# Four pieces of work moved ahead of stage borders, and another way to spread the norms' inverses

## The diff under test

- Layer 0: the value products and the centring of the input, until now the first work of the attention's block, are done inside the projection's block, in two new PSUM banks. The first pack's query part is loaded once the query stores have landed, before the key part. The projection's semaphores are given back after its block.
- Norms: the inverse is first laid on the diagonals of four 128 x 128 blocks (`diagonal`, VectorE, 512 columns), and one matmul with constant weights spreads it for each group. TensorE spreads group 0 before it sums group 3, and VectorE scales group 0 before it inverts group 3.
- Layer 0's routing: the first chunk's rows are stored and loaded by column group, with semaphores of their own.
- Layer 1's projection: another order of the work on all engines (the two query halves of groups 0 and 1 ahead of the keys), query loads issued once query stores have landed, then key loads.
- Layer 1's experts: routing products, high and low part of X and the split of expert 0's weights move into the norm's block; the weights are loaded first.

```diff
+    def __init__(self, nc):
+        self.nc, self.taken = nc, []
+    def __call__(self, name):
+        self.taken.append(self.nc.alloc_semaphore(name))
+        return self.taken[-1]
+    def give_back(self):
+        self.nc.clear_and_free_semaphores(self.taken)
...
         tok, heads = slice(b * S, (b + 1) * S), slice(q * HQ, (q + 1) * HQ)
         got = self.pack_loaded[s]
+        if q == 0:
+            sp.wait_ge(self.q_stored[b], self.Q_STORES)
         for r in range(NPART):
             rows = slice(r, PAIRS, NPART)
             sp.dma_start(self.QP[s][rows], self.QS[heads, :, :, tok].rearrange("h i d t -> (i d) h t")).then_inc(got, 16)
+        if q == 0:
+            sp.wait_ge(self.stored[b], self.STORES)
+        for r in range(NPART):
+            rows = slice(r, PAIRS, NPART)
             sp.dma_start(self.KP[s][rows], self.KS[heads, r:r + 3, :, tok].rearrange("h i d t -> (i d) h t")).then_inc(got, 16)
...
                     shared.store_norms(sp, g)
-                sp.wait_ge(consts_loaded, len(consts) * 16)
-                sp.wait_ge(shared.stored[0], shared.STORES)
                 shared.load(sp, 0)
...
+                def values(g):
+                    if g == 0:
+                        pe.wait_ge(shared.ahead_loaded, 32)
+                    if g >= 2:
+                        pe.wait_ge(v_kept, g - 1)
+                    for t in range(GW // P):
+                        at = g * GW + t * P
+                        last = nc.tensor.matmul(psV[g % 2][:, t * P:(t + 1) * P], X[:, at:at + P], shared.WV[:], start=True, stop=True)
+                    last.then_inc(v_ready, 1)
+                def centre_input(g):
+                    if g == 0:
+                        pe.wait_ge(consts_loaded, len(consts) * 16)
+                    pe.wait_ge(v_kept, NG + g - 1)
+                    nc.tensor.matmul(psV[g % 2][:], consts["centre"][:], X[:, grp(g)], start=True, stop=True).then_inc(v_ready, 1)
                 project(0)
...
+                for g in range(NG):
+                    centre_input(g)
             @block.scalar
             def _(act):
+                def keep_values(g):
+                    act.wait_ge(v_ready, g + 1)
+                    nc.scalar.activation(shared.V[:, g * (GW // P):(g + 1) * (GW // P)].rearrange("p n c -> p (n c)"), psV[g % 2][:], ACT.Copy)\
+                        .then_inc(v_kept, 1)
                 for g in range(NG):
                     for m, ps in enumerate((psQ, psK)):
...
                         act.wait_ge(rest_done, g * 2 + m + 1)
                         nc.scalar.activation(part[:, m, 1, grp(g)], rest[:, m, grp(g)], ACT.Copy).then_inc(part2, 1)
+                    if g == 2:
+                        keep_values(0)
+                for g in range(1, NG):
+                    keep_values(g)
+                for g in range(NG):
+                    act.wait_ge(v_ready, NG + g + 1)
+                    nc.scalar.activation(X[:, grp(g)], psV[g % 2][:], ACT.Copy).then_inc(v_kept, 1)
             @block.vector
...
+        shared.passing.give_back()
...
-                pe.wait_ge(shared.ahead_loaded, 32)
-                for b in range(B):
-                    values(b)
-                for b in range(B):
-                    centre_input(b)
                 pe.wait_ge(shared.ones_loaded, 64)
...
             def _(act):
-                for b in range(B):
-                    act.wait_ge(ring_filled, b + 1)
-                    nc.scalar.activation(V[:, b * KB:(b + 1) * KB].rearrange("p n c -> p (n c)"), ring[b][:], ACT.Copy).then_inc(ring_read, 1)
-                for b in range(B):
-                    act.wait_ge(ring_filled, B + b + 1)
-                    nc.scalar.activation(X[:, b * S:(b + 1) * S], ring[(B + b) % RING][:], ACT.Copy).then_inc(ring_read, 1)
                 act.wait_ge(gamma_ready, 3)
...
+    def diagonal(self, dve, g):
+        dve.wait_ge(self.inv, self.base + g + 1)
+        blocks = self.Q[g][:].rearrange("p (t c) -> p t c", c=P)
+        self.nc.vector.scalar_tensor_tensor(blocks, self.consts["ident"][:].unsqueeze(1).to_broadcast([P, GW // P, P]), float(P),
+                                            self.inv_of[:, g].unsqueeze(2).to_broadcast([P, GW // P, P]), ALU.mult, ALU.mult)\
+            .then_inc(self.diagonals, 1)
     def spread_inverse(self, pe, g):
-        pe.wait_ge(self.inv, self.base + g + 1)
-        for t in range(GW // P):
-            last = self.nc.tensor.matmul(self.S[g][:, t * P:(t + 1) * P], self.inv_of[:, g, t:t + 1].to_broadcast([P, P]),
-                                         self.consts["ident"][:], start=True, stop=True)
-        last.then_inc(self.spread, 1)
+        pe.wait_ge(self.diagonals, self.base + g + 1)
+        self.nc.tensor.matmul(self.S[g][:], self.consts["mean_of"][:].to_broadcast([P, P]), self.Q[g][:], start=True, stop=True)\
+            .then_inc(self.spread, 1)
+    def variances_and_spreads(self, pe):
+        for g in range(NG - 1):
+            self.variance(pe, g)
+        self.spread_inverse(pe, 0)
+        self.variance(pe, NG - 1)
+        for g in range(1, NG):
+            self.spread_inverse(pe, g)
+    def diagonals_and_scales(self, dve):
+        for g in range(NG - 1):
+            self.invert(dve, g)
+            self.diagonal(dve, g)
+        self.rescale(dve, 0)
+        self.invert(dve, NG - 1)
+        self.diagonal(dve, NG - 1)
+        for g in range(1, NG):
+            self.rescale(dve, g)
     def rescale(self, dve, g):
...
-                sp.wait_ge(stored, 16 * NG)
-                for c in range(CHS, CHS + NR):
+                    sp.dma_start(routing[:, grp(g)], RT[:, grp(g)]).then_inc(stored[g], 16)
+                for g in range(NG):
+                    sp.wait_ge(stored[g], 16)
+                    for e, p0, p1 in segments(CHS):
+                        sp.dma_start(ROUTE[CHS % NR][p0:p1, grp(g)], routing[e, grp(g)].partition_broadcast(p1 - p0))\
+                            .then_inc(first_rows[g], 16)
+                for c in range(CHS + 1, CHS + NR):
                     load_route(c)
                 for n in range(FIRST_WEIGHED, N + LAG):
...
                     dve.wait_ge(mul_done, n + 1)
-                    if g == 0:
+                    if c == CHS:
+                        dve.wait_ge(first_rows[g], 16 * len(list(segments(c))))
+                    elif g == 0:
...
+                        store(g, w, 1, first_stored[w // 2])
+                sp.wait_ge(first_stored[0], 2 * NV * 16)
                 for g in range(2):
-                    for w in range(NV):
-                        for i, written in enumerate((part1, part2)):
-                            sp.wait_ge(written, g * NV + w + 1)
-                            store(g, w, i, first_stored)
-                sp.wait_ge(first_stored, 2 * NV * 2 * 16)
+                    mp.load_q_group(sp, 0, g, mp.first_loaded[g])
+                sp.wait_ge(first_stored[1], 2 * NV * 16)
                 for g in range(2):
-                    mp.load_first(sp, g)
+                    mp.load_k_group(sp, 0, g, mp.first_loaded[g])
             @block.tensor
             def _(pe):
                 pe.wait_ge(loaded, 16 * (len(W) + 1))
-                def first(g):
+                def kv_product(g):
                     xg = X[:, grp(g)]
...
+                kv_product(0)
+                q_product(0)
+                kv_product(1)
+                lat_product(0)
+                q_product(1)
+                k_product(0)
+                lat_product(1)
+                k_product(1)
+                kv_product(2)
+                q_product(2)
+                kv_product(3)
+                q_product(3)
+                pe.wait_ge(cor_loaded, 32)
+                keep_busy(psV, 4)
+                lat_product(2)
+                pe.wait_ge(ones_set, 1)
+                values(0)
+                k_product(2)
+                lat_product(3)
+                values(1)
+                pe.wait_ge(val_done, count(1, 3))
+                keep_busy(psK[1], 3)
+                k_product(3)
...
+                first_part(0, 0)
+                first_part(0, 1)
+                copy_kv(1)
+                copy_lat(0)
+                second_part(0, 0)
+                first_part(1, 0)
+                second_part(0, 1)
+                first_part(1, 1)
+                copy_lat(1)
+                second_part(1, 0)
+                first_part(0, 2)
+                second_part(1, 1)
+                first_part(0, 3)
+                second_part(0, 2)
+                first_part(1, 2)
+                second_part(0, 3)
+                first_part(1, 3)
+                copy_kv(2)
+                second_part(1, 2)
+                second_part(1, 3)
+                copy_kv(3)
+                for w in range(2):
+                    first_part(2, w)
+                copy_lat(2)
+                for w in range(2):
+                    first_part(3, w)
+                keep_values(0)
```

(122 more changed lines are left out.)

234 lines of the change are left out of this document (103 added, 131 removed).

## The computation

```python
x = L0_attn_q
x = layernorm(x + L0_attn(x))   # exp(-gamma*scale*max(|q|^2 - 2qk + |k|^2, 0)), kept where key > query, times v, then Wo
x = layernorm(x + L0_ffn(x))    # 64 experts of width 88, sigmoid routing, top 8 in 4 of 8 groups, and one shared MLP
x = layernorm(x + L1_attn(x))   # q = x@W_q; latent = (x@W_k + x@W_v)@W_down; k, v = latent@W_up_k, latent@W_up_v
                                # scores * exp(-0.01*|i-j|), softmax, times v, then W_o
x = layernorm(x + L1_ffn(x))    # 8 experts of width 512, tanh gelu, softmax routing, top 2, and one shared expert
# layernorm(x) = (x - mean) / sqrt(var + 1e-5) over the 128 features
```

## Where the time went without the edit

| | |
|---|---|
| median of three runs | 1330.66 us |
| profiled execution | 1337.09 us, its span 1335.2 us |
| TensorE, VectorE, ScalarE, GpSimd busy in the span | 95%, 81%, 68%, 32% |
| layer 0's attention: its first product starts at | 31.42 us |
| scaling of the norms (`rescale`, first and last start) | 214.7 to 218.9, 631.5 to 635.5, 1092.6 to 1096.5, 1327.5 to 1331.7 us |
| layer 1: projection's first product, attention's first scores | 636.74 us, 670.47 us |
| layer 1's experts: first routing product, first product of an expert | 1097.71 us, 1103.30 us |

### Profiler output for the unedited kernel

One profiled execution on the slowest core, in us unless ns is written; L12 is line 12 of the kernel. 1 busy time (PEld: TensorE's weight loads), 2 busy tenths in 40 slices (PEclk: granted clock), 3 DMA queues, 4 the chain that ended last, 5 costly groups with the idle time before them and its releaser, 6 DMA issues. The chain is left out here.

```text
span 1335.2 us, 21183 instructions
## 1 busy us (share of the span) xinstructions
PE 1271.2 (95%) x7366; PEld 717.4 (54%) x7366; DVE 1088.0 (81%) x1754; ACT 914.5 (68%) x1546; POOL 425.2 (32%) x913
## 2 busy tenths in 40 slices
PE   5999998899999999999999999999999999999998
PEld 1322227678787878787322322332232266777777
DVE  5588874779999999997687889888888547788886
ACT  4899984356665656564527888888888847677774
POOL 4477773102121222120532532452253222213110
PEclk8899998999999999998998999999999988999998
DMA  5423200177766777663265554334332010121200
GB/s 151 128 65 82 81 8 27 51 160 168 154 162 156 160 161 168 151 150 121 79 152 105 151 142 130 99 87 120 96 98 50 22 34 32 66 95 48 95 32 32
DMA packets 69956, 135.80 MB, mean 102 GB/s; under 512 B 13000, under 2 KB 44297, under 8 KB 63049
## 3 DMA queue, kind: packets, MB, share of 16 engines
q1 hardware_dynamic: 68696, 133.40, 39.7%
q10 hardware_dynamic: 1152, 1.05, 0.2%
HBM read 116.93 MB, written 16.29 MB: 100 GB/s over the span
## 5 line engine op out<-in xcount | busy, mean ns | idle before, releaser
L1778 ACT ACTIVATE a_PR<-n1a_C 128x512 f32<-128x512 f32 x576 | 299.5, 602 | 83.0 <-PE n1a_C L1684 82.8
L1793 DVE CUSTOM_DVE_ANT_0 OC_last<-a_mring,a_COR 128x1024 bf16<-128x1024 f32 x256 | 302.9, 1219 | 45.8 <-PE a_mring L1651 45.3
L1621 POOL TENSOR_SCALAR_AFFINE_SELECT a_PR<-a_PR 128x128 f32<-128x128 f32 x512 | 136.2, 296 | 253.9 <-ACT a_PR L1778 253.4
L981 ACT ACTIVATE e_HH<-e_T 128x512 fp32r<-128x512 f32 x176 | 110.9, 633 | 126.1 <-DVE e_T L1021 123.4
L1684 PE MATMUL n1a_C<-a_QP,a_KP 74*128 74x512 bf16 (+3 forms) x768 | 177.0, 333 | 4.7 <-ACT a_PR L1778 3.5
L893 POOL TENSOR_TENSOR e_HL<-e_T,e_HH 128x512 fp32r<-128x512 f32 x43 | 69.6, 1619 | 292.8 <-ACT e_HH L981 292.8
L1703 PE MATMUL n1a_C<-a_PR,a_V 128*9 128x512 f32 (+3 forms) x1536 | 152.2, 492 | 0.0
L459 DVE TENSOR_SCALAR a_PR<-a_PR,a_lo,a_hi 128x1024 f32<-128x1024 f32 (+1 forms) x160 | 118.5, 764 | 36.4 <-ACT a_PR L433 36.2
L1684 PEld LDWEIGHTS n1a_C<-a_QP,a_KP 74*128 74x128 bf16 x768 | 56.9, 98 | 160.0 <-ACT a_PR L1778 120.0
L2094 DVE TENSOR_TENSOR e_HL<-e_GL,e_HH 128x512 fp32r<-128x512 f32 x144 | 109.5, 764 | 38.1 <-ACT e_HH L2057 34.4
L1013 DVE TENSOR_TENSOR e_T<-e_SG,e_psU 128x512 f32<-128x512 f32 x184 | 125.2, 681 | 15.0 <-PE e_psU L908 13.9
(11 more groups left out here) (285 smaller groups left out, 2314.4 us busy)
## 6 DMA issues: line engine op xcount, KB each, us to landing
e_ROUTE<-routing SPq DMA_DIRECT2D x24, 704.0 KB
a_QP<-q_parts SPq DMA_DIRECT2D x72, 192.0 KB
e_RAW<-in_w_chunks SPq DMA_DIRECT2D x46, 192.0 KB, 3.7
a_QM<-q_parts SPq DMA_DIRECT2D x64, 128.0 KB, 2.9
e_GATE<-gates SPq DMA_DIRECT2D x8, 1024.0 KB, 4.6
e_ROUTE<-routing SPq DMA_DIRECT2D x8, 640.0 KB
a_KP<-k_parts SPq DMA_DIRECT2D x24, 192.0 KB
e_ROUTE<-routing SPq DMA_DIRECT2D x8, 576.0 KB
```

The source lines that it names most:

```text
L981: nc.scalar.activation(HH[n % NH][:], T[n % NTR][:], ACT.Copy).then_inc(high_done, 1)
L1621: last = nc.gpsimd.affine_select(out=d, in_=d, compare_op=keep, fill=0.0, base=0, pattern=[[step, P]], channel_multiplier=-step)
L1778: nc.scalar.activation(PR[:, g % NPR, j, :], ring[n % NRING][:], ACT.Exp).then_inc(s_read, 1)
L1793: nc.vector.tensor_tensor_reduce(out=junk[:, i % 2, :], in0=mring[k % 2][:], in1=COR[:, c:c + S], scale=1.0, scalar=-3.0e38, op0=ALU.mult, ...
```

## Timing with the edit

Change in run time: -0.40%.

| | before | after |
|---|---|---|
| median (lowest to highest) | 1330.36 us (1327.74 to 1333.92, 9 runs) | 1325.99 us (1319.25 to 1331.39, 9 runs) |
| ratio, 95% interval | | 0.9960, 0.9941 to 0.9979 |
| profiled execution, mean granted TensorE clock | 1337.09 us, 0.969 | 1331.39 us, 0.968 |
| same program again, beside other kernels | 1332.67 us (19 runs) | 1326.24 us (6 runs), ratio 0.9946, 0.9929 to 0.9963 |

The change brings 4.4 to 6.4 us where 17 us were forecast. Both profiles shown are slow draws of their kernel: the one of before lies 7 us above its median, the one of after is the slowest of nine.

A forecast was written before the change was run, and what follows sets the result against it. TensorE is busy 95% of the span, but the change acts at block borders, where engines stand still or the wrong one works. Gains 7 + 4 + 3 + 2 + 1 = 17 us off 1330.7 give about 1314 us, range 1306 to 1322 us.

The forecast's parts named there:

- four other places: Layer 1's projection 4 us, layer 1's experts 3 us, norms 2 us, routing rows 1 us at most.
- Layer 0, forecast 7 us: Layer 0's attention start: border moves to about 32 us at best, first exponential from 42.21 to 34 to 36 us; 7 us gained.
- Layer 1's projection, forecast 4 us: Before layer 1's first scores: queries first, parts done some 3 us earlier, loads follow closer; 4 us gained.
- The start of layer 1's experts, forecast 3 us: First expert's product: GpSimd's 4.44 us on low weights moves under the norm, border about 2 us later; 3 us gained.
- the long stages between the borders keep their pace: Stages between block borders: expected to keep their pace, so the total gain is the sum of the borders' gains.
- The norms, forecast 2 us: Four norms: TensorE's work hardly falls, only the wait before the first scaling shrinks; 0.5 us each, 2 us.
- The 5 us forecast for the two parts: Norms and layer 1's experts' start together: 2 us and 3 us gained.
- The routing rows, forecast 1 us at most: Layer 0's routing rows: 1 us gained at most.

## Afterwards

### Why the prediction was wrong

**The main cause of the outcome.** The kernel became 4.4 to 6.4 us faster (ratios 0.9960 and 0.9946), and that is about what layer 0's part brings: with the value and centring products back at the start of layer 0's attention and the old order of its pack loads, and all else changed, the kernel took 1332.4 us, against 1332.1 us for the kernel before beside it (ratio 0.9999). The forecast of 1314 us added 10 us for four other places, and together those bring nothing that shows. Two steps failed: the norms got no shorter, and the experts lost behind their earlier start what the start had gained.

**Layer 0, forecast 7 us: right, a little too large.** The forecast had the attention's block open at 32 us at best; the last copy of the centred input ends at 34.5 us and the first scores start at 34.98 us. It also counted the whole 10.8 us from the first value product to the first exponential as values and centring, while the first scores, which stay, start 1.1 us before the exponential. The first exponential starts at 36.3 us instead of 42.2 us, 5.9 us earlier, and undoing the part costs 6.2 us (1332.4 us against 1326.2 us). The attention keeps its pace of 18.9 us for each pass in the second profile of the changed kernel, which is 5.9 us ahead of the kernel before at the first exponential and still 5.9 us ahead at the last scaling of norm 1. So the earlier start reaches the end.

**Layer 1's projection, forecast 4 us: mechanism right at the border, worth in the total open.** The forecast said that query loads issued first would end the wait of the first scores, and they did: these start 30.0 us after the projection's first product in the second profile, instead of 32.7 us with the old order and 33.7 us in the kernel before. But the border then waits for the block's remaining work, and five filler products of TensorE end last, so the 4.6 us by which the parts were made earlier did not all get through. In all seven profiles with the new order these fillers end last, 0.2 to 1.5 us after VectorE; leaving them out was not tried. With the old order put back alone the kernel took 1327.4 us, 1.1 us more than the changed kernel by the medians and 2.7 us by the ratios (0.9966 against 0.9946). The intervals (0.9947 to 0.9986, 0.9929 to 0.9963) allow anything from nothing to some 6 us, so the forecast 4 us is neither confirmed nor excluded.

**The start of layer 1's experts, forecast 3 us: failed.** The step "the low part of the weights is gone from the border, 3 us gained" holds at the border: on the mean the first expert's product comes 4.3 us after the last scaling, instead of 6.9 us, so 2.6 us earlier. What failed is the premise that the long stages between the borders keep their pace. From the first expert product to the last norm the changed program takes 217.9 to 218.2 us in six profiles, the kernel before 216.1 us: about 2 us more. With the old start put back it was 217.1 and 216.8 us, although both of these profiles had a stretch at half clock in the experts that the others do not have. The loss is spread over all experts: 60 steps in their middle, at full clock, take 86.8 us in all six profiles and 86.1 to 86.2 us in the three with the old start, which makes 1.5 us over the 144 steps (an estimate, 0.64 us x 144 / 60). Of the six products of a step the first with the high parts of X and the weights takes 397 ns instead of 391 ns. With this part undone the kernel took 1322.9 us, 3.3 us less than the changed kernel. The traces account for no loss of that size, and part of it may be chance; but a gain of 3 us is excluded, as the two intervals together allow at most some 2 us.

**The norms, forecast 2 us: failed.** The forecast saw that four products of 512 columns stream as much as sixteen of 128, and still counted 0.5 us a norm for the earlier first scaling. The block's border waits for the last scaling, and that did not come earlier: at the same granted clock both forms take the same time from the first copy to the last scaling, 12.3 us and 12.3 us in norm 2 at a mean clock of 0.72, 14.4 and 14.3 us in norm 1 at 0.64, 12.7 and 12.8 us at 0.73. The one-column products of group 3 now stand between the first spreading and the other three. All differences between norms in the traces go with the clock: 10.5 to 10.7 us at 0.84 (old form), 8.9 and 9.0 us at full clock (new form). The new form was at 0.72 or 0.73 in 16 of 18 profiled norms 2 to 4 and the old form in four of nine; whether the form has a part in that is open. With the norms undone the kernel took 1323.7 us, 2.5 us less than the changed kernel; with norms and experts' start both undone 1322.7 us (ratio 0.9931, against 0.9946). The 5 us forecast for the two parts is excluded; what they are worth lies between 1.6 us gained and 5.6 us lost.

**The routing rows, forecast 1 us at most.** The wait of VectorE for them in the kernel before (engine and line, releaser, us, times, longest), from 218 to 300 us:

```profile
DVE e_T L1021 <- DMA e_ROUTE<-routing: 1.3, 1, 1.3
```

It is gone from the changed kernel's trace. The part was not tried alone. From the last scaling of norm 1 to the first copy of norm 2 the kernel before took 404.3 us, and the six profiles of the new form with as much half clock in that stretch took 402.9 to 405.1 us, so the traces show neither 1 us gained nor none.

**What the forecast left out: the clock.** TensorE is granted full or half clock (2.4 or 1.2 GHz). At the turn of each pass of layer 0's attention TensorE stands still for 0.4 us of every 1 us. In one profile of the changed kernel three turns were followed by half clock and those passes took 20.3 to 20.4 us instead of 18.9 us; in the second profile of the same program there was none. The Trainium skill, in "TensorE: Matmul & The Clock Gate", section "What's actually happening", says that "the default state is throttled, and activity releases the throttle", and that the gate's timing does not restart with the kernel. By that rule full work holds the clock and executions of one program differ; the traces agree: with the idle steps filled by repeated products TensorE was busy 20.00 of 20 us and the clock was 1.00 in all passes, and the two executions of the unchanged program took 166.8 and 162.3 us for the same stretch. Filling did not pay, though: six passes grew by 0.39 us each, the stretch took 162.4 us, and the kernel 1326.3 us. So the clock explains why the first profile seemed to show layer 0's gain lost, and it goes with the spread of nine runs from 1319.25 us (clock 0.975) to 1331.39 us (0.968). It does not explain the missing 10 us in the medians: side by side, the executions of the kernel before and of the changed one had nearly the same median clock, 0.972 and 0.9715.

### What to carry to other kernels

Work moved ahead of a border is worth what the next longest wait at that border leaves, and then what the stage behind it keeps: measure both ends of the stage, not the border alone. Undo the parts of a combined change one by one; here one part is worth as much as the whole gain, and two looked well in the trace and did not bring what was forecast. Before a difference between two traces is explained, look at the granted clock in the same stretch and at a second execution of the same program: two forms of a norm that seemed to differ by 1.6 us took the same time at the same clock.

### What was not expected of the hardware

- Half clock follows a stretch in which TensorE is never idle for more than 0.4 us at a time, but only about 60% busy (1.21 us of 2 us at 84 to 86 us in the first profile, with a mean clock of 0.51 from 86 to 88 us), and it does so in some executions only: none in six of the nine profiles, three or four of the seven turns in the others.
- Over nine executions of the changed kernel the time falls by 12.1 us while the mean clock rises from 0.968 to 0.975, about 1.7 us for each 0.001. More clock is not always less time: the filled kernel's median clock was 0.976 against 0.972, and its median time was 1326.3 us against 1326.0 us.
- The same product of 512 columns took 397 ns instead of 391 ns, at full clock and with as many products, in all six profiles in which the experts' tiles and banks lie anew, against the three in which they lie as before. The layout changed together with the experts' start, so that it is the cause was not shown, nor which tile or bank does it.
